# A recommendation tower on one core: new order of the first half, and a signal for every step of TensorE

**Profile.** How to read it: one execution, slowest core, us unless ns; L and a number is a source line. 1 busy time by engine, 2 the same in 40 slices (tenths; PEclk the granted TensorE clock), 3 DMA queues, 4 the chain that set the end, 5 groups by cost and what they waited for, 6 DMA issues and landing times.

```text
span 636.1 us, 10248 instructions
## 1 busy us (share of the span) xinstructions
PE 406.6 (64%) x4321; PEld 377.9 (59%) x4321; DVE 253.6 (40%) x341; ACT 141.5 (22%) x268; POOL 262.7 (41%) x283
## 2 busy tenths in 40 slices
PE   1207763782839837496556947479382883839997
PEld 1207661781829836396445946369381882829996
DVE  4308862470407504083132812238040560408422
ACT  4105630121202221112301303013030220302521
POOL 6761557046450545407372172712727045450010
PEclk9757976795858869599686986769776896959999
DMA  8913442113211222124121141211412113211021
GB/s 201 234 51 92 145 152 62 44 36 128 61 41 39 80 81 71 35 42 132 34 72 44 28 137 40 63 39 32 136 53 53 35 41 125 61 42 39 9 59 11
DMA packets 44889, 45.76 MB, mean 72 GB/s; under 512 B 32720, under 2 KB 35558, under 8 KB 43948
## 3 DMA queue, kind: packets, MB, share of 16 engines
q1 hardware_dynamic: 33646, 26.52, 16.0%
q0 software_dynamic: 8896, 17.89, 10.9%
q10 hardware_dynamic: 2302, 0.70, 0.5%
HBM read 39.52 MB, written 5.55 MB: 71 GB/s over the span
## 4 chain that ended last, share of the span: by engine, by line
PE 54%; issue 26%; another core or an unknown queue 9%; DVE 6%; ACT 2%; DMA 1%; SPq 0%; ACTq 0%; DVEq 0%
PE work L408 21%; PE gram L437 17%; DVE onehot L559 5%; PE work L421 4%; PE work L463 2%; PE work L464 2%; PE work L465 2%; DVE tab_lo L544 1%; DMA inter<-in_tbl 1%; PE work L492 1%; PE work L480 1%; PE work L482 1%; PE work L481 1%; ACT embT L529 1%
## 5 line engine op out<-in xcount | busy, mean ns | idle before, releaser
L379 POOL DMA_INDIRECT emb<-in_tbl,ids_all x272 | 258.8, 951 | 307.2 <-PE work L421 226.2
L559 DVE TENSOR_TENSOR onehot<-ids_bc,row_idf 125x1024 fp32r<-125x1024 int32 (+2 forms) x232 | 198.6, 921 | 88.6 <-PE work L408 48.8
L437 PE MATMUL gram<-embT 128*54 128x52 f32 x2048 | 115.0, 266 | 166.8 <-issue 146.9
L408 PE MATMUL work<-onehot,tab_hi 125*128 125x256 f32 x672 | 175.2, 300 | 57.5 <-DVE onehot L559 46.8
L437 PEld LDWEIGHTS gram<-embT 128*54 128x54 f32 x2048 | 97.8, 181 | 185.1 <-issue 171.8
L408 PEld LDWEIGHTS work<-onehot,tab_hi 125*128 125x128 f32 x672 | 132.9, 198 | 64.3 <-DVE onehot L559 34.1
L408 PE MATMUL work<-onehot,tab_lo 125*128 125x256 f32 x672 | 168.9, 289 | 0.0
L408 PEld LDWEIGHTS work<-onehot,tab_lo 125*128 125x128 f32 x672 | 133.2, 198 | 0.0
L697 ACT COPY embT<-work 128x512 f32<-128x512 f32 (+1 forms) x41 | 30.3, 792 | 214.6 <-remote 112.5
L705 ACT COPY inter<-gram 118x416 f32<-118x416 f32 x64 | 32.4, 507 | 193.2 <-PE gram L437 160.6
L592 DVE SCALAR_TENSOR_TENSOR x_lo<-work,x_hi 128x512 fp32r<-128x512 f32 x16 | 11.0, 691 | 116.8 <-ACT x_hi L734 116.7
(11 more groups left out here) (56 smaller groups left out, 199.5 us busy)
## 6 DMA issues: line engine op xcount, KB each, us to landing
ids_bc<-in_sel_ids SPq DMA_DIRECT2D x7, 1280.0 KB
grams<-inter SPq DMA_DIRECT2D x64, 84.5 KB
emb<-in_tbl,ids_all POOLq DMA_INDIRECT x272
misc<-in_tbl SPq DMA_DIRECT2D x3, 448.0 KB
inter<-in_tbl SPq DMA_DIRECT2D x3, 448.0 KB
ids_bc<-in_sel_ids SPq DMA_DIRECT2D x4, 256.0 KB, 5.6
misc<-in_bottom SPq DMA_DIRECT2D x8, 128.0 KB
raw_hi<-in_tbl SPq DMA_DIRECT2D x1, 560.0 KB
```

The lines of the kernel that those rows point to most:

```text
L379: pool.indirect_dma_start(out=emb[:, t % TILE_SLOTS, f, :], out_offset=None, in_=gather_tables[f], in_offset=bass.IndirectOffsetOnAxis(ap= ...
L408: mm = nc.tensor.matmul(out, part[0:k, CHUNK_AT[f] + c, :], onehot[0:k, at % RING, i * HALF:(i + 1) * HALF], start=(c == 0 and i % 2 == 0 ...
L437: last = nc.tensor.matmul(gram[side * SIDE:side * SIDE + TWO * NF, n % 2, q, 0:COLS], two.rearrange("d s f -> d (s f)"), two[:, :, 0:NG], ...
L559: nc.vector.tensor_tensor(onehot[0:k, at % RING, 0:width], ids_bc[0:k, four[0]:four[-1] + 1, :].rearrange("p i n -> p (i n)"), row_idf[0:k ...
```

**Starting point.**

| what | value |
|---|---|
| time, median of 3 runs | 637.23 us (636.78 to 638.39) |
| time of the profiled execution | 638.0 us |
| its span in the trace | 636.1 us |
| mean granted TensorE clock | 0.798 of full |
| TensorE busy | 406.6 us (64%) |
| VectorE busy | 253.6 us (40%) |
| ScalarE busy | 141.5 us (22%) |
| GpSimd busy | 262.7 us (41%) |
| chain that ended last | PE 54%, "issue" 26%, unknown queue 9%, DVE 6%, ACT 2% |

**Task.**

```python
e = jnp.stack([tbl_0[ids[:, 0]], ..., tbl_26[ids[:, 26]]], axis=1)      # [2048, 27, 128]
interactions = jnp.einsum('bfd,bgd->bfg', e, e).reshape(B, 27 * 27)
z = jnp.concatenate([bottom, interactions[:, TRIL_IDX]], axis=1)        # 128 + 351
h = jnp.concatenate([z, bottom], axis=1)                                # 607
h = jnp.maximum(h @ W_top1 + b_top1, 0.0)                               # 512
h = jnp.maximum(h @ W_top2 + b_top2, 0.0)                               # 256
y = h @ W_top3                                                          # 1
```

**Modification.** In the first half each set's ids are loaded ahead of its table; the pieces of the two tables of a set alternate; VectorE makes the one-hots of up to four chunks and then splits the pieces that they meet; TensorE waits for `tab_lo` by piece; ScalarE rounds the second table of a set ahead of its last pieces. In all halves every one-hot's last matmul signals `onehot_used` and every filled bank signals `filled`, and every reader waits for its own. The relus of the first layer, which stood behind the first two extractions of a tile, stand ahead of them.

```diff
@@ -64,7 +64,7 @@
     POOL_PACKS = PACKS[5::6]
     SP_PACKS, ACT_PACKS = [[pack for pack in PACKS if pack not in POOL_PACKS][n::2] for n in range(2)]
     POOL_PACKS_OF = [len([pack for pack in POOL_PACKS if pack[3] == c]) for c in range(CH)]
-    assert CH == 3 and M1 == P // QUADS // SPAN
+    assert CH == 3
 
 
     NGR = -(-NGA // 4)
@@ -85,20 +85,15 @@
     TWOS = TWOS[:1] + TWOS[-1:] + TWOS[1:-2] + [([i], k, chunks) for four, k, chunks in TWOS[-2:-1] for i in four]
     TABLE_ORDER = [i for two, _, _ in TWOS for i in two]
 
-    PIECES = [(n, a, min(BANK // D, CHUNKS[i] - a)) for n, i in enumerate(TABLE_ORDER) for a in range(0, CHUNKS[i], BANK // D)]
-    SPLIT_BY = [len([1 for x, _, _ in PIECES if x <= n]) for n in range(NSEL)]
+
+    PIECE = BANK // D
+    PIECES = [(TABLE_ORDER.index(i), a, min(PIECE, CHUNKS[i] - a)) for two, _, chunks in TWOS for a in range(0, chunks, PIECE) for i in two]
+    SPLIT_BY = [max(p for p, (x, _, _) in enumerate(PIECES) if x == n) + 1 for n in range(NSEL)]
     PIECES_OF = [[p for p, (n, _, _) in enumerate(PIECES) if TABLE_ORDER[n] in two] for two, _, _ in TWOS]
+    PIECE_AT = {(n, a): p for p, (n, a, _) in enumerate(PIECES)}
     SETS = [TWOS] + [FOURS] * (HALVES - 1)
     ONEHOTS = [[(j, c) for j, (_, _, chunks) in enumerate(sets) for c in range(chunks)] for sets in SETS]
     OH_AT = [sum(len(one) for one in ONEHOTS[:h]) for h in range(HALVES + 1)]
-
-
-    USED_AT = [OH_AT[h] + n for h in range(HALVES) for n, (j, c) in enumerate(ONEHOTS[h])
-               if n % 2 or n < 4 or c == SETS[h][j][2] - 1]
-
-    def uses_upto(at):
-
-        return len([one for one in USED_AT if one < at]) + 1
     ROW_IDS = sorted({c for _, _, c in FOURS})
     ROW_AT = {c: sum(x for x in ROW_IDS if x < c) for c in ROW_IDS}
     GRAMS = P // QUADS // SPAN
@@ -123,28 +118,13 @@
 
 
     use, fill, used, upto = {}, {}, [0] * BANKS, {}
-    signals = []
-
-
-    def signalled(kind, n, g=0):
-
-        if kind == "rows" and 1 < n < TILES - 1:
-            return g == 1 or (g == NGR - 1 and n % 2 == 1)
-        if kind == "mlp1":
-            return n >= HALVES - 2
-        return kind != "mlp3" or n >= HALVES - 2
-
-    def fill_next(*key):
-        fill[key] = len(signals) + 1
-        if signalled(*key):
-            signals.append(key)
 
     def take(*key):
         n = use["next"] = use.get("next", -1) + 1
         use[key] = (n % BANKS, used[n % BANKS])
         used[n % BANKS] += 1
         if key[0] != "select" and key[:2] != ("mlp1", HALVES - 1):
-            fill_next(*key)
+            fill[key] = len(fill) + 1
 
     def take_mlp(h, *layers):
         for layer in layers:
@@ -171,7 +151,7 @@
     take_mlp(HALVES - 1, "mlp1")
     take_mlp(HALVES - 2, "mlp2")
     for m in range(2):
-        fill_next("mlp1", HALVES - 1, m)
+        fill["mlp1", HALVES - 1, m] = len(fill) + 1
     take_mlp(HALVES - 2, "mlp3")
     take_mlp(HALVES - 1, "mlp2", "mlp3")
     take("y", 0)
@@ -304,6 +284,10 @@
         def _(sp):
             sp.dma_start(ids_all[:, 0:2, :], ids_v[:, 0:2, :]).then_inc(ids_loaded[0], 16)
             for n, i in enumerate(TABLE_ORDER):
+                if i in SET_START:
+                    j = SET_START.index(i)
+                    two = slice(i, i + len(TWOS[j][0]))
+                    sp.dma_start(ids_bc[:, two, :], sel_ids[0][:, two, :].to_broadcast([P, len(TWOS[j][0]), HALF])).then_inc(ids_bc_first[j], 16)
                 ahead = [x for x in range(n) if STAGE_OF[x] == STAGE_OF[n]]
                 if ahead:
                     sp.wait_ge(table_hi, ahead[-1] + 1)
@@ -312,10 +296,6 @@
                 for part in (slice(0, k // 16 * 16), slice(k // 16 * 16, k)):
                     sp.dma_start(stage[STAGE_OF[n]][part, 0:chunks * D],
                                  select_tables[i].rearrange("(p c) d -> p (c d)", c=chunks)[part, :]).then_inc(table_staged[STAGE_OF[n]], 16)
-                if i in SET_START:
-                    j = SET_START.index(i)
-                    two = slice(i, i + len(TWOS[j][0]))
-                    sp.dma_start(ids_bc[:, two, :], sel_ids[0][:, two, :].to_broadcast([P, len(TWOS[j][0]), HALF])).then_inc(ids_bc_first[j], 16)
                 if n == 3:
                     sp.dma_start(ids_all[:, 2:, :], ids_v[:, 2:ID_SLOTS, :]).then_inc(ids_loaded[1], 16)
 
@@ -402,14 +382,14 @@
                     for i, f in enumerate(four):
                         if h == 0 and c == 0:
                             pe.wait_ge(table_hi, TABLE_ORDER.index(f) + 1)
-                            pe.wait_ge(table_lo, SPLIT_BY[TABLE_ORDER.index(f)])
+                        if h == 0 and c % PIECE == 0:
+                            pe.wait_ge(table_lo, PIECE_AT[TABLE_ORDER.index(f), c] + 1)
                         out = banks[i // 2][:, i % 2 * HALF:(i % 2 + 1) * HALF]
                         for part in (tab_hi, tab_lo):
                             mm = nc.tensor.matmul(out, part[0:k, CHUNK_AT[f] + c, :], onehot[0:k, at % RING, i * HALF:(i + 1) * HALF],
                                                   start=(c == 0 and i % 2 == 0 and part is tab_hi),
                                                   stop=(c == chunks - 1 and part is tab_lo), skip_group_check=True)
-                    if at in USED_AT:
-                        mm.then_inc(onehot_used, 1)
+                    mm.then_inc(onehot_used, 1)
 
             def rows(t, groups):
 
@@ -419,8 +399,7 @@
                     out = take_bank("rows", t, g)
                     for j, f in enumerate(features):
                         last = nc.tensor.transpose(out[:, j * P:(j + 1) * P], emb[:, t % TILE_SLOTS, f, :], ident[:, :])
-                    if signalled("rows", t, g):
-                        last.then_inc(filled, 1)
+                    last.then_inc(filled, 1)
 
             def products(t, us):
 
@@ -463,7 +442,7 @@
                         nc.tensor.matmul(out, w1_hi[0:k, c, cols], x_hi[0:k, at, :], start=(n == 0 and m % 2 == 0), stop=False, skip_group_check=True)
                         nc.tensor.matmul(out, w1_hi[0:k, c, cols], x_lo[0:k, at, :], start=False, stop=False, skip_group_check=True)
                         last = nc.tensor.matmul(out, w1_lo[0:k, c, cols], x_hi[0:k, at, :], start=False, stop=(n == CH), skip_group_check=True)
-                        if n == CH and m % 2 and signalled("mlp1", h):
+                        if n == CH and m % 2:
                             last.then_inc(filled, 1)
 
             def mlp2(h):
@@ -480,8 +459,7 @@
                         nc.tensor.matmul(out, w2_hi[:, c, cols], x_hi[:, at, :], start=(c == 0), stop=False)
                         nc.tensor.matmul(out, w2_hi[:, c, cols], x_lo[:, at, :], start=False, stop=False)
                         last = nc.tensor.matmul(out, w2_lo[:, c, cols], x_hi[:, at, :], start=False, stop=(c == M1 - 1))
-                    if signalled("mlp2", h):
-                        last.then_inc(filled, 1)
+                    last.then_inc(filled, 1)
 
             def mlp3(h):
 
@@ -491,8 +469,7 @@
                     for t in range(HALF // P):
                         last = nc.tensor.matmul(out[:, t:t + 1], h2[:, c, t * P:(t + 1) * P], w3[:, c:c + 1],
                                                 start=(c == 0 and t == 0), stop=(c == M2 - 1), skip_group_check=True)
-                if signalled("mlp3", h):
-                    last.then_inc(filled, 1)
+                last.then_inc(filled, 1)
 
             pe.wait_ge(ident_ready, 1)
             for h in range(HALVES):
@@ -554,7 +531,7 @@
                 elif n == 0:
                     dve.wait_ge(ids_bc_loaded, 16 * h)
                 if at >= RING:
-                    dve.wait_ge(onehot_used, uses_upto(at - RING))
+                    dve.wait_ge(onehot_used, at - RING + 1)
                 width = len(four) * HALF
                 nc.vector.tensor_tensor(onehot[0:k, at % RING, 0:width],
                                         ids_bc[0:k, four[0]:four[-1] + 1, :].rearrange("p i n -> p (i n)"),
@@ -631,12 +608,13 @@
 
             for h in range(HALVES):
                 for n, (j, c) in enumerate(ONEHOTS[h]):
-                    if h == 0 and c == 0:
-                        for p in PIECES_OF[j]:
-                            split_piece(p)
                     if h > 1 and n == RING:
                         split_h1(h - 2)
                     one_hot(h, n)
+
+                    if h == 0 and (c % PIECE == PIECE - 1 or c == SETS[0][j][2] - 1):
+                        for i in SETS[0][j][0]:
+                            split_piece(PIECE_AT[TABLE_ORDER.index(i), c // PIECE * PIECE])
                 if h == 0:
                     split_w1_bottom()
                 split_bottom(h)
@@ -675,10 +653,10 @@
                 round_table(PIECES[PIECES_OF[j][0]][0])
 
             def round_others(j):
+                if len(TWOS[j][0]) > 1:
+                    round_table(PIECES[PIECES_OF[j][-1]][0])
                 for p in PIECES_OF[j][2:]:
```

(18 more changed lines are left out.)

**Effect.** Slower: a run takes 1.3% more time than it did.

| | before | after |
|---|---|---|
| median | 636.85 us (10 runs, 635.34 to 638.39) | 645.62 us (9 runs, 641.81 to 649.01) |
| ratio, with its 95% interval | 1 | 1.0133 [1.0108, 1.0158] |
| span of the profiled execution | 636.1 us | 644.6 us |
| mean granted clock | 0.798 | 0.796 |
| VectorE busy | 253.6 us | 254.3 us |

The kernel is 1.33% slower, 8.8 us. No engine has more work: on the page of the kernel after, every engine has the same count of instructions as on the one of before, and VectorE's busy time differs by 0.7 us.

A forecast was written before the change was run, and what follows sets the result against it. It held that TensorE's signals, late while GpSimd issues gathers, stretch each later half, with slack on VectorE and TensorE. Sum: 637 + 17 (signals) - 6 (first half) = 648 us, range 620 to 676.

The forecast's parts named there:

- slower as the likeliest case: Whole kernel: slower at chance 0.57, faster 0.33, within 0.3% 0.10.
- the term for the signals: Later halves: 21 more signals each, five in the last one-hots' gather stretch, cost 2.5 us a half, some 17 us over seven.
- the term for the first half: First half: ids ahead of their table and an earlier VectorE start gain 6 us.
- 5 us for ids that come sooner: First half: broadcast ids ahead of their table may save the 5.00 us in front of the one-hot at 27.19.
- 1 us for a sooner start: First half: VectorE starts about 1 us earlier, which makes the gain 6 us.
- VectorE does as many splits and one-hots as before, in another order: First half: VectorE's count of splits and one-hots stays and only their order changes; no cost was put on it.
- The fifth signal: First half: the 19.54 us stall hangs on onehot_used's fifth signal, which the change leaves as the fifth; no gain expected.
- The rival to the other side: Extra signals cost nothing, first half escapes much of its 19.54 us stall; kernel about 622 us; chance of faster 0.33.

**Why the total held and its terms didn't.**

The forecast was 648 us, in a range of 620 to 676, and slower as the likeliest case; 645.62 us was measured. The total held by luck: the term for the signals was some 14 to 17 us too high and the term for the first half some 14 us too low, and the two made up for each other.

**Main cause.** VectorE's new order in the first half, one-hots ahead of the splits that they need, makes the last split later: 82.6 us instead of 75.2 us. The loads of the weights and of the bottom rows wait in the code for the count of all splits, and the first grams wait for what VectorE makes of them: they began at 90.91 us instead of 83.76 us. VectorE sat 4.68 us in front of the weight's sum instead of 0.20 us, but that is where the delay shows and not an addition to it: from the end of the last split to the first gram it was 8.3 us after and 8.6 us before, and 7.9 to 8.6 us in all eight kernels whose gathers ran freely. With all splits put back ahead of the one-hots, and everything else of the change kept, the kernel took 0.9982 [0.9970, 0.9995] of before; with this in the second and the last of the six sets alone, 1.0004 [0.9983, 1.0024].

**The extra signals: +17 us forecast, none found.** The prediction put 2.5 us on each later half, because a copy began 6 us after the matmul that it waits for. On the chip where it was tried nothing of it was found: with all signals added to the kernel before and the relus moved, and its first half as it was, it took 0.9989 [0.9964, 1.0013] of before. The copy did come later behind its last matmul, 9.7 instead of 6.0 us in the half read. But the end of that stretch goes with the batch of gathers: from GpSimd's first gather to the burst of grams it is 24.2 us there with either set of signals, and over twelve such batches it is 24.1 to 24.3 us before the change and 24.1 to 25.3 us after it. A wait inside that stretch was priced as if it set its end. The Trainium skill, "TensorE: Matmul & The Clock Gate", section "The cost: per-tile semaphore tail", says that the completion increments of the matmuls of concurrent tiles serialize and fits 26.3 ns to each; by that figure the 164 extra ones of the whole kernel, counted from the code, would be an estimated 4.3 us, or 0.7%, if none were hidden. The measured interval ends at 0.13%, so there at most a part of that shows. The halves, which the prediction put at about 72 us each, start their one-hots 72.2 to 77.0 us apart in the kernel before; no term used that number.

**The first half: -6 us forecast, +1.35% found.** The first half's order alone, without the signals, took 1.0135 [1.0119, 1.0152] of before, some 8.5 us. This is the step that failed most, as even its sign was wrong. It added 5 us for ids that come sooner and 1 us for a sooner start. The 5 us were a misreading: the idle time ahead of the ninth one-hot, which ran at 27.19 us, was put down to its ids. By the packets of the trace these had landed by 13.6 us, and by 11.6 us in the kernel after. With the ids first and the splits back ahead of the one-hots, the ninth one-hot ran only at 32.48 us, right behind the fourth signal of TensorE at 32.39 us, for which it waits too. In the kernel after it ran at 22.13 us, and even that was worth nothing, as the next three waited for signals, until 47.99 us. The sooner start was small too (the first matmul at 12.70 instead of 13.10 us). What was left out is what hangs on a split: "VectorE does as many splits and one-hots as before, in another order" was true and taken for a proof that the order is free. Behind a split stand a staging buffer and the load of the next table into it, and behind the last one the loads of the weights and of the bottom rows.

**The fifth signal.** The prediction held that VectorE's 19.54 us stall in the first half, in front of a one-hot that waits for the fifth signal of `onehot_used`, would stay. The stall did stay, and ended as late as before. In the kernel after the tenth, eleventh and twelfth one-hots ran at 29.76, 38.89 and 47.99 us; in the kernel before the tenth and eleventh from 47.44 us on and the twelfth at 51.00 us. The consequence was missed: before, the second set's six splits ran ahead of the stall (done at 22.1 us), after, behind it (the first two done at 49.9 us). With the second set alone put back the kernel took 1.0046 [1.0014, 1.0078] of before.

**How the parts share the loss.** With the splits of the last set alone put back ahead of its one-hots the kernel took 1.0038 [1.0018, 1.0058] of before; there the last split and the first grams each came 5 us earlier. VectorE's order also costs where no signal is late: with the second tile's gathers held, which removes the stall, the kernel after took 1.0108 [1.0072, 1.0143] and the kernel before 1.0019 [1.0003, 1.0036]. So the loss doesn't need late signals; there too the last split came later (62.0 against 52.3 us) and VectorE waited 4.29 us for the weights. How much of the 1.33% belongs to the second and to the last set isn't settled closer, as the gains of the two overlap.

**The rival to the other side** was that the first half escapes a large part of its 19.54 us stall. It didn't. The twelfth one-hot ran between 48.0 and 51.0 us in seven of the eight kernels whose gathers ran freely, with either order, and at 40.83 us in one; with the second tile's gathers held it ran by 28.1 us with either order. The stall depends on the gathers.

**Open.** In the two profiled executions 2.6 us of the 8.5 us come behind the first tile's grams. That stretch was 545.9 us before and 548.5 us after. On another chip it was 538.0 to 539.8 us in four kernels, with either order and either set of signals, so the 2.6 us may be no more than the scatter of single executions. But they may also be a small cost of the signals. In the kernel after, four of the twelve later batches are 0.3 to 1.2 us longer from first gather to burst, some 3 us in all; the profile of the kernel with the second set's splits alone put back, on a chip where the kernel before takes 637 us too, shows the same in four batches. On two other chips, where the kernel before takes 632 us, six kernels with all signals show none of it (24.2 us at most). The signals alone were timed on one of those, so a cost of up to some 3 us on the first chip is not excluded; one of 17 us is.

**What to carry to other kernels.**

Before an operation is moved behind another one, list what waits for it, loads above all, and not only its reader; look in the code for waits on a count, which can hold back more than the buffer asks for. The last operation of a phase that lets the next phase's loads start is worth the most: put it ahead of work that can cover the load. A wait that lies inside a stretch whose end another engine sets can cost nothing, however long it looks; measure the stretch from that engine's start, over several of its batches, before it is priced. And before idle time is put down to a load, find out when the load landed.

**What the runs showed of the hardware.**

While GpSimd issues gathers, one each 1.25 us, some signals of TensorE reach VectorE late, and the trace records the semaphore's own update as late (29.74, 38.86 and 47.97 us for the fifth, sixth and seventh in the kernel after). Matmuls of the fifth to eighth one-hots had started by 19.6 us in the kernel after, and the one-hots that wait for the fifth, sixth and seventh came at 29.76, 38.89 and 47.99 us, 9.1 us apart. With the gathers of the second tile held, GpSimd was done with the first batch at 24.1 us, and they came from 25.43 to 27.46 us. The number of signals shows no clear effect: the sixth one-hot's signal came at 47.42 and 31.65 us in two kernels that signal only some one-hots (the kernel before, and the change without its signals), and at 38.86 and 49.21 us in two that signal all (the kernel after, and the same with the splits put back). The runs show that it goes with the gathers; whether it is their issue or their data that holds the signals was not tried. In the later halves the first of 17 gathers starts 20.0 us ahead of the last. In the half read of the kernel before, TensorE's grams came one at a time, 0.7 to 1.4 us apart, between 378 and 387 us; their first run at full pace began 24.1 to 24.3 us after the first gather in all twelve batches of the kernel before. Holding the gathers gained nothing in all (the kernel before with the hold took 1.0019 of its time), as they then ran later: the last split ended at 52.3 instead of 75.2 us, yet the grams of the first tile were done at 91.4 instead of 90.2 us.
